# RWKV cross-attention and a 64-expert layer on one core: routing and residual work moved between engines

## The chip, the cores and the metric

One core of one Trainium2 chip runs the whole program as a single launch. The metric is the device time of that launch in microseconds (us), as the median of several runs. The engines are named as in the profile: PE is TensorE's matmul, DVE is VectorE, ACT is ScalarE, POOL is GpSimd, SP is SyncE. They run side by side, each takes its own instructions strictly in order, and semaphores tie them together.

## The reference

```
x: 8 sequences of 256 tokens, 512 channels; ctx: the same shape
k = layernorm(x);  v = ctx
wkv scan over the tokens (per channel):           w = -exp(decay), u = time_first
    ww = u + k_t;  q = max(pp, ww)
    y_t = (exp(pp-q)*aa + exp(ww-q)*v_t) / (exp(pp-q)*bb + exp(ww-q))
    q2 = max(pp+w, k_t);  aa, bb, pp = exp(pp+w-q2)*aa + exp(k_t-q2)*v_t, ..., q2
x = x + y
h = layernorm(x)
scores = softmax(h @ gate.T)                      64 experts
keep the 3 best of 8 groups of experts, then the 6 best experts of what is kept
pos = rank of each choice in its expert's queue, in token order; slot = min(pos, 191)
y  = sum over the 6 choices of weight * expert(token in that slot)   (silu(x Wg) * (x Wu)) Wd
x = x + y + shared expert(h)                      hidden size 704
```

A slot that several tokens share (an expert with more than 192 choices) holds the last of them, and all of them read that one.

## The kernel before

The program has a front stage and an expert stage. The front stage (the first third of the time) is a loop over the 8 sequences. Step `i` does the attention of sequence `i`, and beside it the routing and the shared expert of sequence `j = i-1`; the last pieces of sequence `i-2` end in it too. The steps are written out for 0, 1 and the last, and a hardware loop runs the ones between. After step 7 comes a tail for the routing of the last sequence. It ends in the tables from which tokens are gathered. The expert stage then runs 32 pairs of experts and a final pass; the change doesn't touch it.

Everything on an engine stands in the order in which `step(i)` of that engine's block writes it. Nothing is rearranged, so the order of the work is the order of the code. What matters in a step, with lines of the kernel before:

- DVE: low part of hT (L869); statistics of the next x for the first norm (`bn_stats` L834, `aggregate` L840); row maximum of the logits (L895); scans `bb` (L1042) and `aa` (L1049); `take_y` of sequence i-2, which adds a shared-expert tile from PSUM to the residual (L876); the three products that give y (L1071 to L1076) with `product(0)` in front of them; subtraction of y from x (L1084); `where` (L947), which finds the positions of the six largest scores; `choices` (L959), a 6 x 64 one-hot per token; `chosen` (L965), the sum of the one-hot over the six, which is the mask; the running maximum and three differences (L1014 to L1019), the last of them `d3` with the time-first bonus in it; `last_token` (L977); `position_products` and `positions` (L984, L989), which read the rank of each choice out of a 64-wide row; `one_hot` (L1005), the slots.
- ACT: exponentials for the scan, softmax, `normalise` (L622) for the first norm of the next sequence (tile kn) and the second norm of this one (tile hx, the same buffer), Ln and Exp for the quotient (L659, L661), a table load, then `silu` and `split` of the shared expert, a table load back, and the eviction of hT (L683).
- PE: logits (L1422), `down(j, 0)` of the shared expert (L1358), `slots` (L1385), `up` 0 and 1 (L1346), `down(j-1, 1)`, transposes of kn (L1333), `up` 2, transposes of y (L1406), `up` 3 and 4, `place` (the ranks), `up` 5, transposes of h, and the transposes of the overflow mask (L1376), behind which the next logits wait.
- POOL: the small arithmetic of both norms (`norm`, L451 to L456), `split` (L469), `token_numbers` (L479, L480), `bound` (L496, clamps `d3`), and a DMA that adds the context to x.

`product(m)` is L847 for hidden chunk m; `silu(m)` on ACT (L599) goes ahead of it and `split(m)` (L607 on ACT, L469 on POOL) behind it. `down` waits for all six splits. ACT's `silu(0)` stands behind the first norm, Ln, Exp and a table load, and DVE's `product(0)` waits for it.

## Time and profile before

| what | value |
|---|---|
| median of 3 runs | 1164.49 us (1162.45 to 1165.27) |
| the profiled execution | 1165.93 us, its span 1164.3 us |
| mean granted TensorE clock | 0.952 |
| PE busy | 1023.6 us, 88% of the span |
| DVE busy | 927.0 us, 80% |
| ACT busy | 710.8 us, 61% |
| POOL busy | 569.8 us, 49% |

The span runs from the first to the last instruction of the profiled execution; the 1.6 us around it are start and end. Busy shares are means over stages with different limits. A timeline row has the start, the duration, the engine, the line, the operation and its tiles, and in brackets how long the engine stood idle before it and what ended that idle time.

### The profile page before, as it was taken

How to read it: one execution, taken by the hardware profiler on the slowest of the kernel's cores; microseconds unless marked ns; L12 is line 12 of the kernel's file. 1: busy time of each engine (PE TensorE's matmuls, PEld its weight loads, DVE VectorE, ACT ScalarE, POOL GpSimd, SP SyncE). 2: the span in 40 equal slices, each digit the busy share in tenths (PEclk: the TensorE clock that was granted, in tenths of full speed). 3: DMA queues.
4: the chain of work that ended last, by engine and by line, in shares of the span. 5: the costliest groups of instructions: out<-in, count | busy, mean ns of one | idle time of the engine just before them, and what ended most of it. 6: DMA issues, size and time to landing. Idle time of an engine off the chain costs nothing.

```text
span 1164.3 us, 19837 instructions
## 1 busy us (share of the span) xinstructions
PE 1023.6 (88%) x6227; PEld 939.6 (81%) x6227; DVE 927.0 (80%) x1433; ACT 710.8 (61%) x1103; POOL 569.8 (49%) x649
## 2 busy tenths in 40 slices
PE   0467697697699889999999999999999999999965
PEld 0366686686688789999999999999999999999942
DVE  6899989989987568878878878878878888887733
ACT  2644434444433258778778778878878877877720
POOL 5544525525514424555555555465555466466340
PEclk9988898898999989999999999999999999999987
DMA  8202112212112568999999999999999999999639
GB/s 291 69 25 73 57 36 74 74 36 56 56 19 89 194 213 253 285 270 271 270 272 273 271 278 263 278 273 265 267 282 269 268 279 268 269 271 274 146 53 310
DMA packets 83323, 228.26 MB, mean 196 GB/s; under 512 B 11232, under 2 KB 11360, under 8 KB 83168
## 3 DMA queue, kind: packets, MB, share of 16 engines
q1 hardware_dynamic: 58688, 168.85, 43.7%
q0 software_dynamic: 24608, 59.08, 23.2%
q8 instruction: 14, 0.23, 0.1%
q14 instruction: 13, 0.11, 0.0%
HBM read 188.22 MB, written 39.67 MB: 196 GB/s over the span
## 4 chain that ended last, share of the span: by engine, by line
PE 79%; DVE 11%; issue 3%; ACT 3%; POOL 2%; DMA 1%; DVEq 0%; SPq 0%; POOLq 0%; ACTq 0%
PE bank L1476 21%; PE bank L1489 14%; PE bank L1518 11%; PE bank L1520 8%; PE bank L1358 6%; PE bank L1346 6%; PE bank L1466 2%; PE bank L1422 2%; DVE pp L1014 1%; PE bank L1557 1%; PE bank L1498 1%; PE bank L1467 1%; DVE d L1019 1%; DVE mask L965 1%; PE bank L1385 1%
## 5 line engine op out<-in xcount | busy, mean ns | idle before, releaser
L555 POOL DMA_INDIRECT y_rows<-rows,si x128 | 224.5, 1754 | 290.9 <-issue 214.7
L1476 PE MATMUL bank<-whi_gu,xp 128*128 128x352 f32 x1024 | 262.0, 328 | 0.0
L1149 DVE TENSOR_TENSOR wlo_gu<-raw_gu,whi_gu 128x1408 fp32r<-128x1408 f32 x126 | 203.9, 1619 | 31.3 <-ACT whi_gu L706 31.3
L1476 PEld LDWEIGHTS bank<-whi_gu,xp 128*128 128x128 f32 x1024 | 181.2, 189 | 0.0
L706 ACT ACTIVATE whi_gu<-raw_gu 128x1408 fp32r<-128x1408 f32 x126 | 170.2, 1376 | 0.8
L1489 PE MATMUL bank<-whi_gu,xp 128*128 128x352 f32 x512 | 166.1, 327 | 3.0 <-DVE xp L1232 3.0
L1489 PE MATMUL bank<-wlo_gu,xp 128*128 128x352 f32 x512 | 165.8, 325 | 0.0
L1476 PE MATMUL bank<-wlo_gu,xp 128*128 128x352 f32 x512 | 165.4, 323 | 0.0
L1518 PE MATMUL bank<-whi_d,hp 128*128 128x512 f32 (+1 forms) x384 | 156.6, 408 | 2.1 <-DVE rows L1270 2.1
L541 POOL DMA_INDIRECT xg<-hx_rows,gi x96 | 104.3, 1087 | 49.8 <-POOL gi L537 29.2
L1346 PE MATMUL bank<-hT_hi,sgu_hi 128*128 128x256 f32 (+1 forms) x384 | 113.3, 295 | 9.5 <-DVE th L847 8.9
L1346 PE MATMUL bank<-hT_lo,sgu_hi 128*128 128x256 f32 (+1 forms) x384 | 109.8, 286 | 0.0
L1346 PE MATMUL bank<-hT_hi,sgu_lo 128*128 128x256 f32 (+1 forms) x384 | 109.8, 286 | 0.0
L469 POOL TENSOR_TENSOR shid_lo<-th,shid_hi 128x256 fp32r<-128x256 f32 (+1 forms) x46 | 36.2, 793 | 141.5 <-ACT shid_hi L607 141.0
L1254 DVE SCALAR_TENSOR_TENSOR xall<-xall,wcol,bank 128x352 f32<-128x352 f32 x64 | 37.2, 581 | 81.8 <-ACT xall L738 81.8
L1489 PEld LDWEIGHTS bank<-whi_gu,xp 128*128 128x128 f32 x512 | 97.4, 190 | 4.6 <-DVE xp L1232 3.2
L1489 PEld LDWEIGHTS bank<-wlo_gu,xp 128*128 128x128 f32 x512 | 97.4, 190 | 1.4
L1476 PEld LDWEIGHTS bank<-wlo_gu,xp 128*128 128x128 f32 x512 | 96.9, 189 | 0.0
L1518 PEld LDWEIGHTS bank<-whi_d,hp 128*128 128x128 f32 (+1 forms) x384 | 72.8, 190 | 16.5 <-issue 2.5
L738 ACT ACTIVATE xall<-bank 128x352 f32<-128x352 f32 x64 | 29.8, 465 | 85.6 <-PE bank L1476 85.6
L1346 PEld LDWEIGHTS bank<-hT_hi,sgu_hi 128*128 128x128 f32 (+1 forms) x384 | 71.6, 186 | 12.6 <-DVE th L847 11.8
L1224 DVE TENSOR_TENSOR wlo_d<-raw_d,whi_d 128x1024 fp32r<-128x1024 f32 x64 | 77.8, 1216 | 0.8 <-ACT whi_d L714 0.8
(211 smaller groups left out, 2542.6 us busy)
## 6 DMA issues: line engine op xcount, KB each, us to landing
raw_gu<-in_wgu SPq DMA_DIRECT2D x126, 704.0 KB, 5.6
raw_d<-in_wd SPq DMA_DIRECT2D x64, 512.0 KB, 4.3
raw_d<-in_wd SPq DMA_DIRECT2D x64, 192.0 KB, 5.5
xall<-in_x SPq DMA_DIRECT2D x8, 512.0 KB, 3.8
v<-in_ctxv SPq DMA_DIRECT2D x8, 512.0 KB, 3.3
xall<-in_ctxt POOLq DMA_DIRECT2D x8, 512.0 KB, 5.7
hx_rows<-kn SPq DMA_DIRECT2D x8, 512.0 KB, 2.8
y_rows<-xall SPq DMA_DIRECT2D x8, 512.0 KB, 3.0
```

The source lines that it names most:

```text
L541: pool.indirect_dma_start(out=xg[s][:, h, :], out_offset=None, in_=hx_dram[:, :], in_offset=bass.IndirectOffsetOnAxis(ap=gi[s][h][:, :], a ...
L555: pool.indirect_dma_start(out=y_dram[:, :], out_offset=bass.IndirectOffsetOnAxis(ap=si[s][h][:, :], axis=0), in_=from_rows, in_offset=None ...
L706: nc.scalar.activation(whi_gu[s][:, n * k:n * (k + 1), :], raw_of(e, s)[:, n * k:n * (k + 1), :], ACT.Copy).then_inc(S["whi_gu_done"], 1)
L1149: V.tensor_tensor(wlo_gu[s][:, n * k:n * (k + 1), :], raw_of(e, s)[:, n * k:n * (k + 1), :], whi_gu[s][:, n * k:n * (k + 1), :].bitcast(F3 ...
L1224: V.tensor_tensor(wlo_d[s][:, 0:2, :], raw_d[s][:, 0:2, :], whi_d[s][:, 0:2, :].bitcast(F32), ALU.subtract)
L1254: V.scalar_tensor_tensor(hid[s], sil[0], wcol[of][:, s:s + 1], GA[:, 1, 0:M], ALU.mult, ALU.mult).then_inc(S["hida_done"], 1)
L1346: r = mm(UP[m % 2][0:w, q * SEQ:(q + 1) * SEQ], a[:, k, q * MS + m0:q * MS + m0 + w], z[:, k, :], start=(k == 0 and n == 0), stop=(k == DC ...
L1358: r = mm(DN[:, :], a[0:w, m, t * P:(t + 1) * P], z[0:w, m, :], start=(m == 0 and n == 0), stop=(m == len(SC) - 1 and n == 2))
L1476: r = mm(GA[:, q, 0:M], part_a(xp[of], P, k, s, half), w[s][:, k, q * M:(q + 1) * M], start=(k == 0 and n == 0), stop=(k == DC - 1 and n = ...
L1489: r = mm(GB[:, h, 0:M], part_b(xp[of], P, k, s), w[s][:, k, h * M:(h + 1) * M], start=(k == 0 and n == 0), stop=(k == DC - 1 and n == 1))
L1518: mm(RA[:, :], part_a(hp, w, c, s, half), wt[s][0:w, c, :], start=(c == 0 and n == 0), stop=(c == len(MC) - 1 and n == 2))
L1520: r = mm(RB[:, :], part_b(hp, w, c, s), wt[s][0:w, c, :], start=(c == 0 and n == 0), stop=(c == len(MC) - 1 and n == 1))
```

## The change

Six things are moved or rewritten in the front stage.

1. The first norm. DVE's `bn_stats` and `aggregate` of x go. ACT runs over the two tiles twice: a copy with an accumulated sum (`first_sums`), then a square with the negative mean as bias and an accumulated sum (`first_squares`). POOL turns the sums into the mean between the two, and into scale and shift after them (`norm_first`).
2. The residual addition of the shared expert. DVE's two `take_y` go. ACT copies the tile from PSUM to a buffer, and POOL adds it to the residual (`add_y`). In the tail DVE still adds the last ones.
3. The time-first bonus. `d3` becomes one subtraction on DVE; POOL adds the bonus and takes the minimum with 40, in four instructions (`bound`).
4. Routing. The six largest are no longer found by position. `match_replace` overwrites them, and what was overwritten is the mask. The rank matmul carries the expert's number too (64 times the rank plus the number), so that six maxima over the masked codes give both; three small instructions take them apart. The one-hot of the choices is built from that, later in the step.
5. `token_numbers` goes from POOL to ACT, one step later, and `slots` with it: on PE it stands behind `down(j-1, 1)` of the next step, with the two operands exchanged, so that 12 matmuls of 192 columns stand for 24 of 128.
6. The transposes of the overflow mask move with `slots`. The logits no longer wait for them or for their eviction.

At the end of the tail two small matmuls (`ids`) put the two halves of the table together, and PE waits in front of them for two copies on DVE.

```diff
...
+            def norm_first(n, k):
+                pool.wait_ge(S["xsum_ready"], n + 1)
+                hold(pool)
+                nc.gpsimd.tensor_scalar(nmean1[:, :], xsum[:, :], -1.0 / D, None, ALU.mult).then_inc(S["nmean1_ready"], 1)
+                pool.wait_ge(S["xsq_ready"], n + 1)
+                hold(pool)
+                nc.gpsimd.tensor_scalar(ve[:, :], xsq[:, :], 1.0 / D, EPS, ALU.mult, ALU.add).then_inc(S["pool_step"], 1)
+                pool.wait_ge(S["pool_step"], 9 + 2 * k + 1)
+                nc.gpsimd.tensor_tensor(rstd1[:, :], ve[:, :], mhalf[:, :], ALU.pow).then_inc(S["pool_step"], 1)
+                pool.wait_ge(S["pool_step"], 9 + 2 * k + 2)
+                nc.gpsimd.tensor_tensor(shift1[:, :], nmean1[:, :], rstd1[:, :], ALU.mult).then_inc(S["rstd1_ready"], 1)
...
+            def add_y(j, t):
+                pool.wait_ge(S["y_copied"], NT * j + t + 1)
+                xt = xall[:, bass.ds(NT * j + t, 1), :].rearrange("p a d -> p (a d)")
+                nc.gpsimd.tensor_tensor(xt, xt, yrow, ALU.add).then_inc(S["y_evac"], 1)
...
-                nc.gpsimd.tensor_scalar(d3[:, :, :], d3[:, :, :], FAR, NEG, ALU.min, ALU.max).then_inc(S["d3_ready"], 1)
+                for g in range(DC):
+                    r = nc.gpsimd.tensor_scalar(d3[:, g, :], d3[:, g, :], ufirst[:, g:g + 1], FAR, ALU.add, ALU.min)
+                r.then_inc(S["d3_ready"], 1)
...
+                    norm_first(i + 1, 2 * i + 1)
...
+                if has_two_before(i):
+                    add_y(i - 2, 0)
                 if some:
                     split(i - 1, 0)
+                if has_two_before(i):
+                    add_y(i - 2, 1)
+                if some:
                     split(i - 1, 1)
...
+            def take_y(j, t):
+                act.wait_ge(S["down_done"], NT * j + t + 1)
+                act.wait_ge(S["zero_out"], 96)
+                if any_yet(NT * j + t):
+                    act.wait_ge(S["y_evac"], NT * j + t)
+                nc.scalar.activation(yrow, DN[:, :], ACT.Copy).then_inc(S["y_copied"], 1)
...
+            def first_sums(n):
+                act.wait_ge(S["x_in"], 16 * (n + 1))
+                hold(act)
+                for t in range(NT):
+                    c = nc.scalar.activation(kn[:, t, :], xall[:, bass.ds(NT * n + t, 1), :].rearrange("p a d -> p (a d)"),
+                                             ACT.Copy, accum_out=xsum[:, t:t + 1])
+                c.then_inc(S["xsum_ready"], 1)
+            def first_squares(n):
+                act.wait_ge(S["nmean1_ready"], n + 1)
+                hold(act)
+                for t in range(NT):
+                    c = nc.scalar.activation(kn[:, t, :], xall[:, bass.ds(NT * n + t, 1), :].rearrange("p a d -> p (a d)"),
+                                             ACT.Square, bias=nmean1[:, t:t + 1], accum_out=xsq[:, t:t + 1])
+                c.then_inc(S["xsq_ready"], 1)
...
+                if has_two_before(i):
+                    token_numbers(i - 2)
...
+                    first_sums(i + 1)
+                    first_squares(i + 1)
+                if has_two_before(i):
+                    take_y(i - 2, 0)
+                if not last:
                     normalise(i + 1, kn, rstd1, shift1, "rstd1_ready", "kn_ready")
...
+                if has_two_before(i):
+                    take_y(i - 2, 1)
+                    overflow(i - 2)
...
-                if some:
-                    overflow(i - 1)
...
+            def bounds(j):
                 dve.wait_ge(S["route_step"], ROUTE_STEPS * j + 10)
+                V.tensor_copy(v8[:, :, TOPK:8], tmp[:, :, EXP:EXP + 2]).then_inc(S["route_step"], 1)
+            def taken(j):
+                dve.wait_ge(S["route_step"], ROUTE_STEPS * j + 11)
                 hold(dve)
                 for t in range(NT):
-                    r = V.max_index(i8[:, t, :], v8[:, t, :], tmp[:, t, :])
+                    r = V.match_replace(out=left[:, t, :], in_to_replace=v8[:, t, :], in_values=tmp[:, t, :], imm_value=GONE)
                 r.then_inc(S["route_step"], 1)
...
+            def chosen(j):
+                dve.wait_ge(S["route_step"], ROUTE_STEPS * j + 12)
+                V.tensor_scalar(maskb[:, :, :], left[:, :, 0:EXP], STAY, None, ALU.is_lt).then_inc(S["mask_ready"], 1)
...
+                dve.wait_ge(S["pos_done"], j + 1)
+                V.tensor_tensor(code[:, :, :], pos, maskb[:, :, :], ALU.mult).then_inc(S["route_step"], 1)
...
+                for t in range(NT):
+                    r = V.max(c8[:, t, :], code[:, t, :])
+                r.then_inc(S["route_step"], 1)
+            def code_parts(j):
+                dve.wait_ge(S["route_step"], ROUTE_STEPS * j + 16)
+                V.tensor_scalar(posel[:, :, :], c8[:, :, 0:TOPK], -(EXP + 1) / 2.0, 1.0 / EXP, ALU.add, ALU.mult).then_inc(S["route_step"], 1)
+                dve.wait_ge(S["route_step"], ROUTE_STEPS * j + 17)
+                V.tensor_scalar(posel[:, :, :], posel[:, :, :], ROUND, -ROUND, ALU.add, ALU.add).then_inc(S["route_step"], 1)
+                dve.wait_ge(S["route_step"], ROUTE_STEPS * j + 18)
+                V.scalar_tensor_tensor(i6[:, :, :], posel[:, :, :], -float(EXP), c8[:, :, 0:TOPK], ALU.mult, ALU.add).then_inc(S["route_step"], 1)
...
-                V.tensor_reduce(mask[:, :, :], eq6[:].rearrange("p t j e -> p t e j"), AX.X, ALU.add).then_inc(S["route_step"], 1)
...
-                V.tensor_copy(maskb[:, :, :], mask[:, :, :]).then_inc(S["mask_ready"], 1)
...
-                for t in range(NT):
-                    r = V.tensor_tensor(pe6[:, t], eq6[:, t], pos[:, t, :].unsqueeze(1).to_broadcast([P, TOPK, EXP]), ALU.mult)
-                r.then_inc(S["route_step"], 1)
...
-                V.tensor_reduce(posel[:, :, :], pe6[:], AX.X, ALU.add).then_inc(S["route_step"], 1)
...
-                for g in range(DC):
-                    r = V.scalar_tensor_tensor(d3[:, g, :], kb[:, g, 1:PAD], ufirst[:, g:g + 1], pp[:, g, 0:SEQ], ALU.add, ALU.subtract)
-                r.then_inc(S["a_ready"], 1)
+                V.tensor_tensor(d3[:, :, :], kb[:, :, 1:PAD], pp[:, :, 0:SEQ], ALU.subtract).then_inc(S["a_ready"], 1)
...
-                    dve.wait_ge(S["x_in"], 16 * (i + 2))
-                    hold(dve)
-                    bn_stats(i + 1, 0)
-                    bn_stats(i + 1, 1).then_inc(S["stats_step"], 1)
                 route(row_maximum)
-                if not last:
-                    aggregate(mv1, "stat1", 2 * i + 2)
...
-                if has_two_before(i):
-                    take_y(i - 2, 0)
...
-                route(where)
+                route(bounds)
                 dve.wait_ge(S["wkv_step"], WKV_STEPS * i + 3)
                 hold(dve)
                 bn_stats(i, 0)
                 bn_stats(i, 1).then_inc(S["stats_step"], 1)
-                route(where_float)
-                aggregate(mv2, "stat2", 2 * i + 2 if last else 2 * i + 3)
+                route(taken)
+                aggregate(mv2, "stat2", i + 1)
                 route(product, 2)
-                route(choices)
                 route(chosen)
                 route(gate_weights)
...
                 route(last_token, 0)
                 route(last_token, 1)
-                if has_two_before(i):
-                    take_y(i - 2, 1)
-                route(position_products)
+                route(codes)
                 route(product, 5)
-                route(positions)
+                route(chosen_codes)
+                route(code_parts)
+                route(choices)
...
+            dve.wait_ge(S["lastr_done"], 1)
+            V.tensor_scalar(tz[:, :, :], ids, 0.0, None, ALU.is_equal)
+            V.tensor_scalar(tval[:, :, :], ids, -1.0, None, ALU.add).then_inc(S["table_step"], 1)
...
-                for h, n in enumerate(SLOTS):
-                    for t in range(NT):
-                        for k in range(TOPK):
-                            r = mm(TAB[h][0:n, 0:2 * EXP], slot1h[:, t, k, h * SA:h * SA + n], val1h[:, t, k, :],
-                                   start=(is_first(j) and t == 0 and k == 0), stop=(is_last(j) and t == NT - 1 and k == TOPK - 1))
+                for t in range(NT):
+                    for k in range(TOPK):
+                        r = mm(TAB[:, :], val1h[:, t, k, :], slot1h[:, t, k, :],
+                               start=(is_first(j) and t == 0 and k == 0), stop=(is_last(j) and t == NT - 1 and k == TOPK - 1))
...
                 if has_two_before(i):
                     down(j - 1, 1)
+                    overflow(j - 1)
+                    slots(j - 1)
...
-                if some:
-                    overflow(j)
                 pe.wait_ge(S["hT_ready"], i + 1)
-                if some:
-                    pe.wait_ge(S["ovfT_ready"], i)
...
                     down(j, 0)
-                    slots(j)
...
```

How the orders differ. On DVE, step 1, from the subtraction of y to the running maximum. Before:

```order
L1084 TENSOR_TENSOR xall<-xall,bank 128x512 x2
L947 MAX_INDEX i<-v,tmp 128x8 x2
L834 BN_STATS st<-xall 128x6 x2
L952 CAST i<-i 128x12
L840 BN_AGGR mv<-st 128x2 x2
L847 TENSOR_TENSOR th<-th,bank 128x256
L959 TENSOR_TENSOR eq<-iota_e,i 128x384 x2
L965 TENSOR_REDUCE mask<-eq 128x128
L969 CAST maskb<-mask 128x128
L972 TENSOR_TENSOR gw<-mask,tmp 128x128
L847 TENSOR_TENSOR th<-th,bank 128x256
L1014 SCALAR_TENSOR_TENSOR pp<-wrep,kb 128x1028
```

After the change:

```order
L1156 TENSOR_TENSOR xall<-xall,bank 128x512 x2
L1020 COPY v<-tmp 128x2x2
L908 BN_STATS st<-xall 128x6 x2
L1027 MATCH_REPLACE left<-v,tmp 128x66 x2
L914 BN_AGGR mv<-st 128x2 x2
L921 TENSOR_TENSOR th<-th,bank 128x256
L1032 TENSOR_SCALAR maskb<-left 128x128
L1038 SCALAR_TENSOR_TENSOR gw<-left,tmp 128x128
L921 TENSOR_TENSOR th<-th,bank 128x256
L1097 SCALAR_TENSOR_TENSOR pp<-wrep,kb 128x1028
L1099 TENSOR_TENSOR e1b<-pp 128x4x256
```

The reduction to the mask (L965), its cast and the one-hot (L959) no longer stand ahead of the running maximum; the copy of two bounds and `match_replace` are new, and `d3` is one row.

On DVE, step 1, behind the running maximum to the slots. Before:

```order
L977 SCALAR_TENSOR_TENSOR lastt<-mask,tokid,lastt 128x64 x2
L984 TENSOR_TENSOR pe<-eq,bank 128x384 x2
L847 TENSOR_TENSOR th<-th,bank 96x256
L989 TENSOR_REDUCE posel<-pe 128x12
L993 SCALAR_TENSOR_TENSOR ovf<-bank,gw 128x128
L997 TENSOR_TENSOR cum<-cum,maskb 128x64 x2
L1005 TENSOR_SCALAR slot1h<-iota_c,posel 128x192 x12
L1009 TENSOR_SCALAR tokid<-tokid 128x2
```

After the change:

```order
L1050 TENSOR_TENSOR code<-bank,maskb 128x128
L921 TENSOR_TENSOR th<-th,bank 96x256
L1056 MAX c<-code 128x8 x2
L1062 TENSOR_SCALAR posel<-c 128x12
L1064 TENSOR_SCALAR posel<-posel 128x12
L1066 SCALAR_TENSOR_TENSOR i<-posel,c 128x12
L1073 TENSOR_TENSOR eq<-iota_e,i 128x384 x2
L1079 SCALAR_TENSOR_TENSOR ovf<-bank,gw 128x128
L1083 TENSOR_TENSOR cum<-cum,maskb 128x64 x2
L1091 TENSOR_SCALAR slot1h<-iota_c,posel 128x192 x12
```

Six short rows and the one-hot (L1073) take the place of the wide products, the wide reduction and the token update.

On ACT, a step of the loop, from the softmax to the first silu, compute rows alone (`val1h` rows are `token_numbers`, `zrow` is the buffer of `take_y`; the second of two tiles is left out where it stands apart). Before:

```order
L629 ACTIVATE ex,ssum<-bank,nmx 128x64 x2
L651 ACTIVATE e<-d 128x1024
L622 ACTIVATE kn<-xall,shift,rstd 128x512
L659 ACTIVATE e1b<-e 128x4x256
L661 ACTIVATE e1b<-e1b 128x4x256
L663 ACT_TABLE_LOAD
L599 ACTIVATE th<-bank 128x256
```

After the change:

```order
L678 ACTIVATE ex,ssum<-bank,nmx 128x64 x2
L687 ACTIVATE val1h<-eq,pid 128x6x64
L688 ACTIVATE val1h<-eq,tileno 128x6x64
L713 ACTIVATE e<-d 128x1024
L663 ACTIVATE kn,xsum<-xall 128x512
L671 ACTIVATE kn,xsq<-xall,nmean 128x512 x2
L638 ACTIVATE zrow<-bank 128x512
L654 ACTIVATE kn<-xall,shift,rstd 128x512 x2
L726 ACTIVATE e1b<-e 128x4x256
L728 ACTIVATE e1b<-e1b 128x4x256
L730 ACT_TABLE_LOAD
L622 ACTIVATE th<-bank 128x256
```

Token numbers, sums, squares and a copy of y now stand ahead of the Ln (L726), and so ahead of the first silu.

## Rows read from the trace of the kernel before

**Rows 1.** Chain that ended last, in order of time: start us, us, what.

```profile
97.11 3.65 PE bank L1422 x16
...
186.84 3.64 PE bank L1422 x16
...
231.42 3.65 PE bank L1422 x16
...
320.25 3.65 PE bank L1422 x16
...
343.51 1.09 PE bank L1406 x8
...
358.19 2.03 PE bank L1422 x16
```

**Rows 2.** Timeline, TensorE, one loop step: start us, us, instruction [idle before it <- releaser].

```profile
185.81 0.47 PE L1376 MATMUL bank<-ident,ovf 128*128 128x128 f32 x1 [7.25 <-DVE ovf L993]
...
195.64 1.63 PE L1385 MATMUL bank<-val1h,slot1h 128*128 128x128 bf16 x24
...
210.94 1.04 PE L1406 MATMUL bank<-ident,e 128*128 128x128 f32 x8
```

**Rows 3.** Timeline, VectorE: one loop step, and the table code of the tail.

```profile
191.15 0.27 DVE L895 TENSOR_REDUCE nmx<-bank 128x2 f32<-128x128 f32 x1
...
195.95 0.69 DVE L876 TENSOR_TENSOR xall<-xall,bank 128x512 f32 x1 [2.14 <-PE bank L1358]
...
206.06 0.41 DVE L847 TENSOR_TENSOR th<-th,bank 128x256 f32<-128x256 f32 x1
...
208.86 1.23 DVE L1076 SCALAR_TENSOR_TENSOR e<-e,d 128x1024 f32<-128x1024 f32 x1
...
212.20 1.28 DVE L1084 TENSOR_TENSOR xall<-xall,bank 128x512 f32 x2 [1.51 <-PE bank L1406]
...
215.69 1.02 DVE L959 TENSOR_TENSOR eq<-iota_e,i 128x384 bf16<-128x384 f32 x2
...
216.75 1.56 DVE L965 TENSOR_REDUCE mask<-eq 128x128 f32<-128x768 bf16 x1
...
226.00 0.40 DVE L847 TENSOR_TENSOR th<-th,bank 96x256 f32<-96x256 f32 x1
...
385.30 0.29 DVE L1186 COPY tabs<-bank 128x128 f32<-128x128 f32 x1 [0.41 <-PE bank L1385]
```

**Rows 4.** Groups of VectorE by line, front stage: total busy, mean ns.

```profile
L1019 DVE SCALAR_TENSOR_TENSOR d<-kb,ufirst,pp 128x256 f32<-128x256 f32 x32 | 14.8, 521 | 0.0
...
L947 DVE FIND_INDEX8 i<-v,tmp 128x8 uint32<-128x64 f32 x16 | 3.3, 219 | 0.0
```

**Rows 5.** Timeline, ScalarE: start of the kernel and one loop step.

```profile
29.55 1.52 ACT L622 ACTIVATE kn<-xall,shift,rstd 128x512 f32<-128x512 f32 x2 [6.08 <-POOL shift L456]
...
191.67 0.19 ACT L629 ACTIVATION_READ_ACCUMULATOR ex<-bank,nmx 128x1 f32 x1
...
201.54 1.06 ACT L659 ACTIVATE e1b<-e 128x1024 f32<-128x1024 f32 x1 [4.87 <-DVE e L1056]
...
203.72 1.28 ACT L663 ACT_TABLE_LOAD   x1
...
228.16 1.08 ACT L683 ACTIVATE hT<-bank 128x512 f32<-128x512 f32 x2
```

**Rows 6.** Groups of ScalarE by line, whole kernel: total busy, mean ns.

```profile
L766 ACT ACTIVATE rows<-bank 128x512 f32<-128x512 f32 x64 | 38.3, 599 | 54.9 <-PE bank L1520 54.9
...
L641 ACT ACTIVATE e1b<-e1b,wdec 128x256 f32<-128x256 f32 x32 | 13.6, 504 | 3.7 <-DVE e1b L1016 3.7
```

**Rows 7.** Timeline, GpSimd: steps 0, 1 and 3.

```profile
48.45 5.30 POOL L496 TENSOR_SCALAR d<-d 128x1024 f32<-128x1024 f32 x1 [1.73 <-DVE d L1019]
...
63.60 2.72 POOL L454 TENSOR_TENSOR rstd<-ve,mhalf 128x2 f32<-128x2 f32 x1
...
222.67 2.60 POOL L480 TENSOR_SCALAR val1h<-eq,tileno 128x384 bf16<-128x384 bf16 x1
```

217 lines of the change are left out of this document (111 added, 106 removed).

## The prediction

> **What bounds the kernel now.** I read the chain of waits first, from the start to the expert stage. Logits (L1422) stand in it once per step, at 97.11 and at 320.25 us, five steps apart [rows 1]: 223.14 / 5 = 44.63 us a step. The expert stage isn't touched, so what the change is worth is what these steps, the start and the tail become.
>
> Next, one loop step on every engine: logits at 186.84 and 231.42 [rows 1], y transposed at 210.94 [rows 2]. That cuts the step in two.
> - First half, logits to y, 24.10 us. PE has no long idle in it. DVE waits 2.14 us for a shared-expert tile [rows 3] and ACT 4.87 us for DVE [rows 5]: PE bounds this half.
> - Second half, y to the next logits, 20.48 us. The idle in front of the overflow transposes is 7.25 us, ended by DVE [rows 2]. DVE subtracts y (212.20), makes choices and mask, scans, and reaches `product(4)` at 226.00 [rows 3]. ACT takes hT at 228.16 for 1.08 us [rows 5], so hT is there at 229.24, and the logits still wait until 231.42, for the overflow mask. DVE bounds this half.
>
> **The second half after the change.** Between the subtraction and `product(4)` go the mask reduction, 1.56 [rows 3], the choices, 1.02 (moved behind) [rows 3], index search with its loads and two casts, about 0.8 (two searches of 0.22, the rest of that size) [rows 4], and three of the four bonus rows: 4 x 0.52 = 2.08 becomes one of about 1.2, the price of an equally large row, 1.23 [rows 3, 4]; less their overlap of 0.1 each that is 0.7. Added: bounds 0.2, two `match_replace` 0.5 (priced as the search, 0.22, and its load, over 66 columns), the mask as one short row 0.2. Sum 1.6 + 1.0 + 0.8 + 0.7 - 0.9 = 3.2 us less, so `product(4)` comes 10.6 and not 13.8 us behind the subtraction. From `product(4)` to hT ready it is 229.24 - 226.00 = 3.24 us as before [rows 3, 5]. Then the logits go: the 2.18 us from 229.24 to 231.42 are gone. Second half 20.48 - 3.2 - 2.1 = 15.2. Bounds: if `match_replace` costs 1 us each it is 16.7; nothing makes it much shorter, since the scan, the differences and the statistics that are left in it are as long as before.
>
> **The first half after the change.** PE's own part stays about 24: 12 matmuls for 24, 1.63 [rows 2], save some 0.4 and the overflow transposes, 0.47 [rows 2], come in. But a second chain gets longer. DVE comes to the row maximum late, as the short routing rows and the choices now lie behind `product(4)`: last token 1.0, codes 0.25, product 0.3, maxima 0.4, three parts 0.6, choices 1.0, overflow and counts 0.5, slots 2.15, hT 1.2, row maximum 0.25, together 7.7; and `product(4)` is 3.3 + 0.1 us ahead of the logits, 0.4 long. So the maximum ends at logits + 4.7 to 5.0 (before: 191.42 - 186.84 = 4.6 [rows 3]). From there, each waiting for the one before:
> - softmax 0.6;
> - token numbers on ACT, four of 384 elements with one pointer. ACT's rows give 0.50 for 256 with one pointer and 0.60 for 512 without [rows 6], so 0.6 each, 0.5 with the overlap: 2.0;
> - the exponential that follows, 1.05;
> - sums, two rows of 0.6 [rows 6] with a read of the accumulator, 0.19, half of it overlapped [rows 5]: 1.4;
> - POOL, mean: 0.5;
> - squares, 1.6;
> - POOL, three small rows: 3.1 (below);
> - normalise, 1.5 [rows 5].
> That is 11.75, so Ln can start at about logits + 16.7; before it started at 201.54 - 186.84 = 14.7 [rows 5]. Ln, Exp and the table load take 3.46 (201.54 to the load's end at 205.00), silu 0.4, `product(0)` and the three products of y 4.03 (206.06 to 210.09) [rows 3, 5], 8.1 with hand-overs: y at logits + 24.8. DVE, freed of both `take_y`, of its 2.14 us wait and of the statistics, stands idle about 4 us in front of `product(0)`: most of the work taken off it buys nothing here. The first half becomes 24.8, 0.7 longer, with ACT and POOL as its bound.
>
> The POOL term is the open one. Alone, such rows take about 0.2, 0.7 and 0.2 us, 1.2 with hand-overs; beside VectorE's scan the power took 2.72 us [rows 7]. I let each of the four (mean; variance, power, shift) wait out what is left of the DVE row that it meets, the end of a scan for the first and rows of 1.2 us for the others: 0.5 and 3.1. Bounds 1.4 and 10 (four scans of 2.3 waited out) for both together.
>
> The Trainium skill ("SBUF — State Buffer", section "Who interferes with whom") has it that a DVE instruction with two SBUF inputs and a GpSimd instruction that reads SBUF exclude each other, for the whole instruction, whoever starts first. The 2.72 us row agrees. By it the bonus on POOL speaks against the change: four reads stand where one stood, each can be shut out, and `add_y` can shut DVE out. A kernel in which that happens every step is the second rival below, whose time is worked out there from rows.
>
> **Edits that I cost at nothing.** `bound` (four rows, 1.5 to 10 us by the 128x384 row that took 2.60 [rows 7]): its result is needed 11 us later, and `split(4)`, `split(5)` behind it have 3 us before `down` waits for them. If that cover is gone PE's half grows. `add_y`, two rows of 1.5 to 3 us: POOL is idle there. The copy of y, 0.6 [rows 6], stands in POOL's shadow for the first tile and behind the k eviction for the second. `slots` a step later: nobody waits for it.
>
> **Sum.**
> - Loop: 24.8 + 15.2 = 40.0 a step, 4.6 less, five steps: -23.1.
> - Step 1: second half shortened by 5.3; but ahead of it the first-norm chain is as late as before, and DVE's low parts stand in it: -4.2.
> - Last step: no norm of a next sequence and no running maximum. Its first half was 343.51 - 320.25 = 23.3 us of PE [rows 1] and stays; of the second, 14.7, the mask no longer holds `up(5)`: -1.4.
> - Start: the first norm needs sums, mean, squares, power in a row with nothing beside them: +2.7. In step 0 the same again ahead of the normalise at 29.55, which waited 6.08 us for POOL already [rows 5]; and the four bonus rows meet DVE's scans (the single clamp took 5.30 us in step 0's second half [rows 7]), and the exponential and the sums wait for them: +2.8. Together +5.5; bounds 3 and 9.
> - Tail: PE waits for two copies of the table, 0.3 and 0.2 with hand-overs [rows 3], and one more product: +0.9.
>
> -23.1 - 4.2 - 1.4 + 5.5 + 0.9 = -22.3 us, on the profiled 1165.93 (span 1164.3, 1.6 around it): 1143.6. The median shown is 1.4 below that execution, so 1142.2 in its terms.
>
> **Rivals.**
> 1. POOL's hops are cheap and PE bounds the first half. For it: before, POOL's norm took 3.3 us and hid. Against: the rows of 2.72. With 1.4 for all of POOL the ACT chain gives 22.6, and PE's 23.7 decides. Then 38.9 a step and +3.5 at the start: 1142.2 - 5.5 - 2 = 1134.7.
> 2. POOL's hops are dear, 6.5 us instead of 3.6, as rows of 2.72 suggest: 42.9 a step, start +7: 1142.2 + 14.5 + 1.5 = 1158.
> 3. GpSimd becomes the bound and the kernel gets slower. `bound` at 4 x 2.6 us ends 6.3 us behind the logits; the two splits, then at 1.5 each, end at + 9.4, and `down(j, 0)`, which could start at + 3.65, waits 5.7 us; PE carries it through to y: 29.8 + 15.2 = 45.0 a step; start +9, the norm hops another 3 us: about 1170. It decides from 4.6 us of new waiting per step on. Against: POOL's rows in that place meet one-input DVE rows mostly.
> 4. The gain is there but as much is lost again, about 1164.
>
> **How the numbers follow.** The forecast has 0.52, rival 1 0.19, rival 2 0.18, rival 3 0.07, rival 4 0.04. The forecast's own range is 1137 to 1149. 8 in 10: 1132 to 1156, which leaves out the slow end and half of rival 2. What a measurement of this kernel can tell from no change is about 0.3%, 3.5 us. Faster 0.89, same 0.04, slower 0.07.
>
> **What would show it.** Step by step in the profile after: logits every 40 us; no wait of TensorE for an overflow mask ahead of them; DVE idle about 4 us ahead of `product(0)`, ended by the silu; ACT waiting for POOL's shift; `product(4)` some 10.6 us behind the subtraction of y; first logits about 5 us later than before. Wrong would be: steps of 43 and more with POOL rows over 2 us in the norm, or `down(j, 0)` waiting for POOL's split; or steps under 39 with DVE not idle; or a start that loses more than 9 us.

## The result, and the profile after it

| | before | after |
|---|---|---|
| median | 1163.8 us (1162.45 to 1165.27, 4 runs) | 1154.61 us (1151.8 to 1155.44, 4 runs) |
| profiled execution | 1165.93 us, span 1164.3 | 1151.8 us, span 1150.2 |
| first logits (start of the matmuls) | 51.47 | 60.09 |
| loop step, mean of five | 44.63 | 41.75 |
| last logits | 358.19 | 347.76 |
| first expert matmul | 408.72 | 397.23 |

The ratio is 0.9917, 95% interval 0.9894 to 0.9939: 9.2 us off the median, for a forecast of 22.3 less. The profiled execution of the changed kernel is the fastest of its four, that of the kernel before is longer than all four of its own, and 2.6 of the 14.1 us between the two profiled ones lie in the expert stage, which wasn't touched; they stay unexplained. So the number to explain is the 11.5 us that the front stage lost, 408.72 - 397.23, where 22.3 were expected.

The page of the changed kernel, its span and its busy times:

```profile
span 1150.2 us, 19774 instructions
PE 1017.2 (88%) x6151; PEld 935.3 (81%) x6151; DVE 896.8 (78%) x1372; ACT 753.6 (66%) x1211; POOL 566.8 (49%) x647
```

TensorE's timeline, the logits of steps 0, 1, 3, 4, 6 and 7 and the y transposes of step 4, then the tail (start us, us, instruction, idle before it and what ended it):

```profile
60.09 3.68 PE L1485 MATMUL bank<-gate_sb,hT 128*128 128x64 f32 x16 [1.18 <-ACT hT L753]
...
101.22 3.68 PE L1485 MATMUL bank<-gate_sb,hT 128*128 128x64 f32 x16 [3.58 <-ACT hT L753]
...
184.82 3.53 PE L1485 MATMUL bank<-gate_sb,hT 128*128 128x64 f32 x16 [3.57 <-ACT hT L753]
...
210.95 1.09 PE L1473 MATMUL bank<-ident,e 128*128 128x128 f32 x8 [0.82 <-DVE e L1148]
...
226.66 3.67 PE L1485 MATMUL bank<-gate_sb,hT 128*128 128x64 f32 x16 [3.58 <-ACT hT L753]
...
309.98 0.77 PE L1485 MATMUL bank<-gate_sb,hT 128*128 128x64 f32 x5 [3.58 <-ACT hT L753]
...
347.76 0.66 PE L1485 MATMUL bank<-gate_sb,hT 128*128 128x64 f32 x4 [2.30 <-ACT hT L753]
...
392.74 0.41 PE L1534 MATMUL bank<-ident,xg 128*128 128x128 f32 x2 [0.19 <-DMA xg<-hx_rows,gi]
...
397.23 0.66 PE L1557 MATMUL bank<-whi_gu,xp 128*128 128x352 f32 x1 [2.98 <-DVE xp L1294]
```

The logits answer to [rows 1], the y transposes to the last row of [rows 2]. The overflow wait of 7.25 us is gone; what ends last ahead of the logits is now ScalarE's hT, and TensorE idles 3.58 us for it. The step shown is 26.13 us to y (24.10 before) and 15.71 from y to the logits (20.48 before).

VectorE's timeline of that step, which answers to [rows 3]:

```profile
190.52 0.28 DVE L969 TENSOR_REDUCE nmx<-bank 128x2 f32<-128x128 f32 x1
...
206.52 0.42 DVE L921 TENSOR_TENSOR th<-th,bank 128x256 f32<-128x256 f32 x1 [3.06 <-ACT th L622]
...
212.41 1.29 DVE L1156 TENSOR_TENSOR xall<-xall,bank 128x512 f32 x2 [0.92 <-PE bank L1473]
...
218.89 1.73 DVE L1099 TENSOR_TENSOR e1b<-pp 128x1024 f32<-128x1024 f32 x1
220.54 1.76 DVE L1100 TENSOR_TENSOR e2b<-kb,pp 128x1024 f32<-128x1024 f32 x1
222.22 1.21 DVE L1101 TENSOR_TENSOR d<-kb,pp 128x1024 f32<-128x1024 f32 x1
223.36 0.41 DVE L921 TENSOR_TENSOR th<-th,bank 96x256 f32<-96x256 f32 x1
...
227.99 3.25 DVE L1091 TENSOR_SCALAR slot1h<-iota_c,posel 128x192 bf16<-128x192 bf16 x12
231.16 1.28 DVE L943 TENSOR_TENSOR hT_lo<-bank,hT_hi 128x512 fp32r<-128x512 f32 x2
```

VectorE idles 3.06 us ahead of product 0, then works without a gap over 0.2 us from the subtraction (212.41) to the next row maximum (232.35). ScalarE at the start and in the same step, for [rows 5]:

```profile
31.34 1.06 ACT L713 ACTIVATE e<-d 128x1024 f32<-128x1024 f32 x1 [7.24 <-POOL d L515]
...
38.10 1.52 ACT L654 ACTIVATE kn<-xall,shift,rstd 128x512 f32<-128x512 f32 x2 [1.59 <-POOL shift L482]
...
201.24 1.52 ACT L654 ACTIVATE kn<-xall,shift,rstd 128x512 f32 x2 [2.64 <-POOL shift L482]
202.66 1.04 ACT L726 ACTIVATE e1b<-e 128x1024 f32<-128x1024 f32 x1
```

GpSimd, for [rows 7]: the bonus at the start, the norm's power, and the bonus in the step:

```profile
23.90 7.41 POOL L515 TENSOR_SCALAR d<-d,ufirst 128x256 f32<-128x256 f32 x4 [7.47 <-DVE d L1101]
...
199.03 1.81 POOL L480 TENSOR_TENSOR rstd<-ve,mhalf 128x2 f32<-128x2 f32 x1
...
223.65 4.85 POOL L515 TENSOR_SCALAR d<-d,ufirst 128x256 f32<-128x256 f32 x4 [2.43 <-DVE d L1101]
228.47 1.41 POOL L495 TENSOR_TENSOR shid_lo<-th,shid_hi 96x256 fp32r<-96x256 f32 x2
```

The view that says most is the chain that ended last, in this step (start us, us, what):

```profile
189.40 1.20 DVE hT_lo L943 x2
...
191.93 0.61 ACT val1h L688
...
194.50 1.23 ACT kn L663 x4
...
199.03 1.81 POOL rstd L480
...
202.76 0.96 ACT e1b L726
...
210.95 1.11 PE bank L1473 x8
...
216.65 2.22 DVE pp L1097
...
229.18 1.32 DVE slot1h L1091 x5
```

In [rows 1] the chain passed through the logits. In this step it doesn't. It goes round in three links: from VectorE's row maximum over ScalarE and GpSimd to Ln; from Ln over product 0 and y to VectorE's subtraction; and from there through VectorE's unbroken run to the next row maximum. TensorE is in it only with the y transposes. The starts of these three rows cut a step of any of the kernels into links that add up. For the kernel before it is a cut for comparison only: there the chain left VectorE at its overflow row (230.06), 17.86 us behind the subtraction, and went through the overflow transposes, the logits and TensorE's work up to y.

| kernel | row maximum to Ln | Ln to subtraction | subtraction to row maximum | this step | mean of five | first logits |
|---|---|---|---|---|---|---|
| before | 10.39 | 10.66 | 23.52 | 44.57 | 44.63 | 51.47 |
| forecast | 12.0 | 9.4 | 18.6 | 40.0 | 40.0 | 57 |
| after | 12.14 | 9.75 | 19.94 | 41.83 | 41.75 | 60.09 |
| bonus on VectorE | 12.15 | 9.85 | 20.27 | 42.27 | 42.10 | 57.21 |
| no bonus, clamp only | 12.14 | 9.75 | 19.83 | 41.72 | 41.78 | 54.91 |
| first norm on VectorE | 9.12 | 9.26 | 21.11 | 39.49 | 39.85 | 54.27 |
| sums early | 8.87 | 10.33 | 19.95 | 39.15 | 40.08 | 60.09 |
| bonus in ScalarE's bias | 12.42 | 9.74 | 18.78 | 40.94 | 40.89 | 54.32 |
| residual addition on VectorE | 11.04 | 9.78 | 20.28 | 41.10 | 41.08 | 60.09 |
| overflow ahead of the logits | 12.15 | 9.40 | 19.95 | 41.50 | 41.64 | 60.09 |
| hT ahead of split 4 | 12.15 | 9.75 | 19.95 | 41.85 | 41.95 | 60.13 |
| one-hot rows in the idle | 12.23 | 9.27 | 18.33 | 39.83 | 40.01 | 60.09 |

The forecast's row is its own terms in this cut: 11.75 from the end of the row maximum, 0.25 for the row itself; 8.1 to y and 1.3 to the subtraction [rows 2, 3]; and what is left of 40.0.

### The profile page after: what moved, and what is told of

It is laid out like the page before. It is cut to its first block, busy times and chain, and to the rows that moved or that the text cites. A ratio compares the mean times of both kernels' runs of the same rounds, so it can differ in the third digit from the quotient of the medians.

```text
span 1150.2 us, 19774 instructions
## 1 busy us (share of the span) xinstructions
PE 1017.2 (88%) x6151; PEld 935.3 (81%) x6151; DVE 896.8 (78%) x1372; ACT 753.6 (66%) x1211; POOL 566.8 (49%) x647
## 4 chain that ended last, share of the span: by engine, by line
PE 67%; DVE 12%; ACT 7%; issue 6%; POOL 4%; DMA 2%; DVEq 0%; POOLq 0%; ACTq 0%; SPq 0%
PE bank L1544 21%; PE bank L1557 14%; PE bank L1586 11%; PE bank L1588 7%; PE bank L1534 2%; PE bank L1408 2%; PE bank L1423 2%; PE bank L1625 1%; DVE pp L1097 1%; DMA y_rows<-rows,si 1%; DVE slot1h L1091 1%; PE bank L1535 1%; PE bank L1566 1%; DVE e2b L1100 1%; POOL rstd L480 1%
## 5 line engine op out<-in xcount | busy, mean ns | idle before, releaser
L495 POOL TENSOR_TENSOR shid_lo<-th,shid_hi 128x256 fp32r<-128x256 f32 (+1 forms) x46 | 42.2, 921 | 88.9 <-ACT shid_hi L630 88.9
```

What stands on the lines that cost most here:

```text
L495: nc.gpsimd.tensor_tensor(shid_lo[0:w, m, :], th[0:w, m, :], shid_hi[0:w, m, :].bitcast(F32), ALU.subtract).then_inc(S["split_done"], 1)
```

## The experiments

All start from the changed kernel. Each time is given as a ratio to the kernel before, run on the same chip; the changed kernel stands at 0.9917. Theory A was that GpSimd's four bonus rows are the miss, since they slow what VectorE does beside them; theory B, that ScalarE's chain with the first norm in it sets the step whatever the bonus does. Theory C came out of the first four runs.

**Bonus back on VectorE.**
```
-   V.tensor_tensor(d3, kb[.., 1:PAD], pp[.., 0:SEQ], ALU.subtract)
+   for g in range(DC):
+       V.scalar_tensor_tensor(d3[:, g], kb[:, g, 1:PAD], ufirst[:, g:g + 1], pp[:, g, 0:SEQ], ALU.add, ALU.subtract)
...
-   for g in range(DC): nc.gpsimd.tensor_scalar(d3[:, g], d3[:, g], ufirst[:, g:g + 1], FAR, ALU.add, ALU.min)
+   nc.gpsimd.tensor_scalar(d3, d3, FAR, NEG, ALU.min, ALU.max)
```


> The bonus goes back into the vector engine's four rows and GpSimd only clamps, in one instruction; all else as changed. Theory A (the four pointer-scalar rows on GpSimd slow what VectorE does beside them, and the clamp's end is late at the start): the twelve one-hot rows fall from 3.25 to about 2.25 us, the two differences of the running maximum from 1.73 and 1.76 to about 1.43 and 1.21, VectorE pays 0.9 back for the bonus, so the loop step goes from 41.84 to about 40.9; the clamp at the start falls from 7.4 us to 1 to 2 and the first logits come about 4 us earlier; in all about 1154.6 - 10 = 1145. Theory B (the scalar engine's chain of token numbers, sums and squares with GpSimd's hops sets the first half, whatever the bonus does): the one-hot rows may speed up, but the step stays within 0.3 us of 41.84 and only the start gains, about 1151.

**No bonus.** Only the second half of that edit; the bonus is left out of the computation.

> The bonus is left out of the computation; GpSimd only clamps, in one instruction of 1024 elements. It prices the four rows on GpSimd by themselves, without what VectorE would pay. Theory A: as with the bonus on VectorE, and 0.9 us a step less in the second half, so a step of about 40.0 (the forecast's own) and about 1139. Theory B: step within 0.5 of 41.84, about 1150.

Measured: 1154.7 us, ratio 0.9913 (0.9898 to 0.9928), and 1149.48 us, 0.9863 (0.9844 to 0.9881). Steps of 42.10 and 41.78. Theory A is right that the bonus costs at the start (2.9 and 5.2 us, for about 4) and that the one-hot rows get shorter without it, and falls on the step. Theory B has both steps, but not the time of the first, 1151: the bonus back on VectorE comes out like the changed kernel, as its step is 0.35 us longer and its start 2.9 shorter. VectorE in the kernel without the bonus, around the clamp:

```profile
218.11 1.05 DVE L1042 SCALAR_TENSOR_TENSOR lastt<-maskb,tokid,lastt 128x64 f32<-128x64 bf16 x1
219.32 0.65 DVE L1042 SCALAR_TENSOR_TENSOR lastt<-maskb,tokid,lastt 128x64 f32<-128x64 bf16 x1 [0.16 <-DVE lastt L1042]
...
222.56 0.81 DVE L1081 TENSOR_TENSOR cum<-cum,maskb 128x64 bf16<-128x64 bf16 x2
223.28 2.26 DVE L1089 TENSOR_SCALAR slot1h<-iota_c,posel 128x192 bf16<-128x192 bf16 x12
```

The one-hot rows are down from 3.25 to 2.26. But the clamp of 1.04 us (at 218.05) falls on the first last-token row, and GpSimd's two splits of the shared expert, 0.72 us each (at 219.17 and 222.37), fall on the second and on the counts: 1.70 us of last-token rows for 0.79 in the changed kernel, and 0.81 of counts for 0.49. The run is 19.83 for 19.94. In the loop four bonus rows cost VectorE no more than one clamp in the same place. And the two differences still take 1.73 and 1.76: the bonus isn't what slows them.

What the four bonus rows did to the one-hot rows is read from the rows of the changed kernel, VectorE and GpSimd:

```profile
228.53 0.73 DVE L1091 TENSOR_SCALAR slot1h<-iota_c,posel 128x192 bf16<-128x192 bf16 x1
228.47 0.72 POOL L495 TENSOR_TENSOR shid_lo<-th,shid_hi 96x256 fp32r<-96x256 f32 x1
...
229.18 0.77 DVE L1091 TENSOR_SCALAR slot1h<-iota_c,posel 128x192 bf16<-128x192 bf16 x1
229.15 0.73 POOL L495 TENSOR_TENSOR shid_lo<-th,shid_hi 96x256 fp32r<-96x256 f32 x1
```

Two of the twelve take as long as the split beside them, against about 0.26 us with nothing on GpSimd. That is nearly all of the lost microsecond. The last bonus row ended at 228.50, and the one-hot rows beside it took 0.26 to 0.40 us; the bonus lengthened the one-hot rows mainly by pushing the two splits back onto them.

**First norm back on VectorE**, with the statistics ahead of the row maximum as in the kernel before.
```
+   bn_stats(i + 1, 0)
+   bn_stats(i + 1, 1).then_inc(S["stats_step"], 1)
    route(row_maximum)
+   aggregate(mv1, "stat1", 2 * i + 2)
...
-   first_sums(i + 1)
-   first_squares(i + 1)
```


> The first norm's statistics go back to VectorE's bn_stats and aggregate ahead of the row maximum; bonus, routing and residual addition as changed. Theory A: the norm on ScalarE is worth what the forecast said; VectorE gets 1.5 us back before the row maximum, and the step is equal or longer (41.8 to 43.3), 1155 to 1163, less 3 at the start. Theory B: ScalarE loses 2.7 us of sums and squares and both GpSimd hops (0.87 and 2.64 us of idle), Ln follows the e sum of VectorE; the first half falls by 2 to 3 us although the row maximum is 1.5 late, step about 39.5, start 3 earlier, about 1140.

**Sums early.**
```
+   first_sums(i + 1)
    softmax_exp(i - 1)
...
-   first_sums(i + 1)
    first_squares(i + 1)
```


> ScalarE takes the sums of the first norm ahead of the softmax exponential, where it idles 2.27 us before the row maximum; nothing else moves. Theory A: the first half is set by VectorE's late row maximum, and what ScalarE does between is hidden from then on by 1 us at most; step 41.3 or more, about 1152. Theory B: 1.3 us of sums and 0.87 us of idle leave the chain from the row maximum to Ln (11.86 to about 9.7), step about 39.7, about 1142; the start does not change.

Measured: 1138.39 us, ratio 0.9771 (0.9757 to 0.9785), and 1141.67 us, 0.9799 (0.9785 to 0.9812). Both as theory B has it, in steps of 39.85 and 40.08. With the norm on VectorE its run is 1.2 longer, and the first link 3.0 shorter. ScalarE with the sums early:

```profile
187.68 0.31 ACT L678 ACTIVATE ex<-bank,nmx 128x64 f32<-128x64 f32 x1 [1.03 <-DVE nmx L973]
...
196.24 1.05 ACT L730 ACTIVATE e1b<-e 128x1024 f32<-128x1024 f32 x1
```

The wait for the row maximum has gone from 2.27 to 1.03 us, since the sums sit in it, and Ln follows the softmax by 8.56 us; the same edge is 202.66 - 190.83 = 11.83 in the changed kernel. ScalarE's order is what the norm's move was paid with. Of the 3.3 us that the first link loses here the mean step gains only 1.7: the second link gets longer, and the chain that ended last runs through the logits and TensorE's work up to y again (141.17 to 167.08), as in the kernel before. So does that of the kernel with the norm on VectorE (254.40). At some 40 us a step TensorE is the next bound.

**The bonus in ScalarE's bias**, no GpSimd row at all; the bound of the exponent moves to the running maximum.
```
+   V.scalar_tensor_tensor(d3, pp[.., 0:SEQ], -30.0, kb[.., 1:PAD], ALU.max, ALU.subtract)
...
-   nc.scalar.activation(e1, d3, ACT.Exp)
+   for g in range(DC): nc.scalar.activation(e1[:, g], d3[:, g], ACT.Exp, bias=ufirst[:, g:g + 1], scale=-1.0)
```


> No GpSimd instruction in the bonus at all: VectorE writes max(running maximum, -30) - k in one instruction, and ScalarE's exponential takes scale -1 and the bonus as its bias, in four instructions (1.7 us for the 1.05 of now). The overflow bound sits on the running maximum instead of on the difference. Theory C (GpSimd takes about its own microsecond of VectorE's time from whichever rows run beside it, one clamp as much as four bonus rows, and gives it back nowhere): last-token rows 0.5 and 0.3, one-hot rows 2.25, row maximum 4.9 to 5.1 us after the logits start for the 5.98 of now; ScalarE pays 0.65 back ahead of Ln; step 41.75 - 0.9 + 0.65 = 41.4, start 5 to 6 us earlier, about 1147. Rival: the row maximum is late for another reason (VectorE's order), stays at 5.9, step 42.4, about 1151.

Measured: 1144.65 us, ratio 0.9831 (0.9812 to 0.9849); steps of 40.89, first logits at 54.32. VectorE, beside the step above:

```profile
176.67 0.27 DVE L1042 SCALAR_TENSOR_TENSOR lastt<-maskb,tokid,lastt 128x64 f32<-128x64 bf16 x1
...
180.29 2.75 DVE L1089 TENSOR_SCALAR slot1h<-iota_c,posel 128x192 bf16<-128x192 bf16 x12
...
184.16 0.28 DVE L967 TENSOR_REDUCE nmx<-bank 128x2 f32<-128x128 f32 x1
```

Of the two, theory C is the one that held, by more than it said (40.9 a step for 41.4): VectorE's run is 1.16 us shorter than in the changed kernel, the row maximum starts 4.52 us behind the logits (179.64) instead of 5.70, and the first link is 0.28 longer, for 0.65 more of exponentials on ScalarE. One-hot rows of 2.25 us it had wrong: they take 2.75, since one of GpSimd's splits (180.93) still falls on them. In these kernels one clamp costs the run about as much as four bonus rows, about a microsecond, and only the kernel with neither is free of it.

**Residual addition back on VectorE**, at its two places of the kernel before; ScalarE's copies and GpSimd's additions go.
```
+   V.tensor_tensor(xt, xt, DN[:, :], ALU.add).then_inc(S["y_evac"], 1)
-   nc.scalar.activation(yrow, DN[:, :], ACT.Copy).then_inc(S["y_copied"], 1)
-   nc.gpsimd.tensor_tensor(xt, xt, yrow, ALU.add).then_inc(S["y_evac"], 1)
```


> The residual additions of the loop go back to VectorE at their old places (one behind the first scan, one behind the last-token rows); ScalarE and GpSimd have none. Theory B (ScalarE's chain ahead of Ln sets the first half): ScalarE's copy of 0.57 sits in the wait for GpSimd's shift and its removal gains nothing; VectorE pays 0.69 twice, of which the second lands ahead of the row maximum: step 41.75 + 0.7 = 42.4, about 1158. Rival (VectorE alone sets the step): + 1.4, 43.1, about 1162.

Measured: 1149.44 us, ratio 0.9863 (0.9847 to 0.9878), step 41.08: 0.7 shorter, where both theories had it longer. The run did lengthen, by 0.34; the first link shortened by 1.1. GpSimd's power:

```profile
197.02 0.72 POOL L480 TENSOR_TENSOR rstd<-ve,mhalf 128x2 f32<-128x2 f32 x1
```

It took 1.81 in the changed kernel, and the 1.09 us between the two are the gain of the first link. The copy of 0.57 us that the edit removes stood in the wait for GpSimd's shift, so it gains nothing by itself. Which VectorE rows the small GpSimd rows meet has changed; why the power came out shorter for it is argued, not shown.

**Overflow transposes ahead of the logits again**, and **hT ahead of split 4**, one edit of order each.
```
    transpose_in(hx, "h_tr")
+   overflow(j)
    pe.wait_ge(S["hT_ready"], i + 1)
```


> TensorE's overflow transpose goes back ahead of the logits of its own step, the table products stay in the next step. VectorE's overflow row ends about 1.0 us after the logits start now (227.66 for 226.66). If the transpose ahead of the logits was the wait that set the step before (7.25 us), the logits are held until VectorE is through its routing: step 41.75 + 1.2 = 43, about 1162. Rival (the gain of the second half came from the shorter row of routing instructions alone): 41.75 + 0.2 at most, about 1155.

```
    silu(i - 1, 5)
+   <hT evacuation>
    split(i - 1, 4)
    nc.scalar.preload_act_table_set(LOGS)
-   <hT evacuation>
```


> ScalarE evacuates the transposed h (feeds the logits) right behind the last silu, ahead of split 4, which waits 1.09 us for VectorE's product behind the three differences, and of the table load of 1.28. First theory (the second half ends in ScalarE's split wait and table load): the logits start 2.0 to 2.5 us earlier behind the y transposes (15.7 to about 13.4); but VectorE's row maximum then comes later behind the logits by as much, because VectorE's one-hot rows do not move: step 41.75 - 0.3 = 41.4 at most, about 1152. Rival (PE and ScalarE set the whole step): step 39.6, about 1142.

Measured: 1153.67 us, ratio 0.9897 (0.9882 to 0.9913), and 1154.77 us, 0.9903 (0.9887 to 0.9918): both like the changed kernel within the intervals, steps of 41.64 and 41.95. One edit delays the logits, the other has them 2.4 us earlier behind y. TensorE in the first, then in the second:

```profile
227.03 0.48 PE L1442 MATMUL bank<-ident,ovf 128*128 128x128 f32 x1 [4.63 <-DVE ovf L1079]
```

```profile
188.17 0.80 PE L1424 MATMUL bank<-sd_hi,shid_hi 128*128 128x512 f32 x1 [3.65 <-POOL shid_lo L495]
...
224.35 2.00 PE L1486 MATMUL bank<-gate_sb,hT 128*128 128x64 f32 x16 [1.17 <-ACT hT L751]
```

The overflow wait is back, 4.63 us of it, and the step is no longer. The logits' wait for hT is down to 1.17 us, and the time comes back as a wait of 3.65 for GpSimd's split. The row maximum keeps its pace in both, 19.95 us behind the subtraction. Of the second experiment the first theory is the nearer one, though its 41.4 at most was missed, of the first the rival. The early hT does one thing more: the logits take 2.00 us (224.35) for 3.67 (226.66). The granted clock over them was 1.00, behind an idle of 1.17 us, and 0.50 in the changed kernel, behind one of 3.58: the 2.4 and the 1.2 GHz level. The idle time alone doesn't settle it: with the bonus in ScalarE's bias the logits took 2.45 us (220.58) behind an idle of 3.58.

**One-hot rows in VectorE's idle**, with the table products behind the y transposes.
```
    route(kept_scores)
+   one_hot(i - 2, 0)
+   one_hot(i - 2, 1)
    route(product, 0)
...
-   route(one_hot, 0)
-   route(one_hot, 1)
```


> The twelve one-hot rows leave VectorE's run between the y subtraction and the row maximum and go where VectorE idles 3.06 us, ahead of product 0 of the next step; TensorE's table products follow behind the y transposes. Nothing is left out and no other engine's order changes. If VectorE's unbroken run (20.2 us from the subtraction to the row maximum) is a link of the loop that sets the step: the row maximum comes 2.0 us earlier behind the logits (3.9 for 5.98; the logits themselves end at 3.5), step 41.75 - 1.9 = 39.8, about 1144. Rival (VectorE's run is covered, ScalarE and GpSimd set the step): unchanged, 41.7, about 1154.

Measured: 1147.37 us, ratio 0.9828 (0.9806 to 0.985), step 40.01. VectorE's next row maximum:

```profile
185.51 0.29 DVE L969 TENSOR_REDUCE nmx<-bank 128x2 f32<-128x128 f32 x1 [0.60 <-PE bank L1489]
```

The run was the link: 1.6 us of 3.25 moved are gained, and what stops the gain there is TensorE's end of the logits (granted clock 0.53 over them).

**Combinations.**

> Three edits together: the first norm's statistics on VectorE, the bonus in ScalarE's bias (no GpSimd row for it), and hT evacuated right behind the last silu. Theory (the step is a loop from VectorE's row maximum through ScalarE to Ln, y and back through VectorE's routing; TensorE is the next bound): the first norm alone gave steps of 39.85 with TensorE nearly without idle from the logits to y, and a wait of 3.57 us ahead of the logits; the bonus takes 0.9 off the way to the row maximum and the early hT takes up to 2.3 of the logits' wait, so about 38.2 a step, start 3 us earlier than with the norm alone: about 1126. Rival (TensorE's wait ahead of the logits comes back elsewhere as a wait for GpSimd's splits): 39.5 a step, about 1134.

> The first norm stays on ScalarE with its sums ahead of the softmax; the bonus in ScalarE's bias, hT right behind the last silu, and the residual addition on VectorE. Same theory: sums early gave 40.08, the bonus takes 0.9 off, the residual addition 0.7, until TensorE bounds it: about 38.5 a step, start 5 us earlier than the changed kernel: about 1129. Rival as for the other combination: 39.8, about 1137.

> The combination of the norm on VectorE, the bonus in ScalarE's bias and the early hT, and with it the one-hot rows ahead of product 0 of the next step. In the combination (38.45 us a step) TensorE still waits 1.2 us ahead of the logits, 1.8 for GpSimd's split, 0.5 ahead of the y transposes and 1.0 for a product. If VectorE's run to the row maximum (172.7 of one-hot rows in it) is still a link, the 0.5 ahead of y goes, and no more, because TensorE bounds the rest: 38.0 a step, about 1126. Rival: VectorE has no idle left ahead of product 0 there, so the rows only move and y comes later: 39 to 40, about 1135.

| kernel | median us | ratio | mean step | first logits |
|---|---|---|---|---|
| norm on VectorE, bonus in the bias, early hT | 1129.42 | 0.9692 (0.9674 to 0.9711) | 38.45 | 51.34 |
| sums early, bonus in the bias, early hT, addition on VectorE | 1135.45 | 0.9736 (0.9717 to 0.9754) | 39.41 | 54.34 |
| the first, and one-hot rows ahead of product 0 | 1131.4 | 0.97 (0.9685 to 0.9716) | 38.72 | 51.31 |

The first beats both kernels: 36 us under the one before, some 25 under the changed one. Its TensorE now waits for others as little as this:

```profile
205.66 2.00 PE L1494 MATMUL bank<-gate_sb,hT 128*128 128x64 f32 x16 [1.18 <-ACT hT L748]
...
209.44 0.80 PE L1432 MATMUL bank<-sd_hi,shid_hi 128*128 128x512 f32 x1 [1.79 <-POOL shid_lo L496]
```

The logits take 2.00 us there, at a granted clock of 1.00. How much of the gain is that, and how much the shorter links, no run separates. The first came near its theory (38.2 and 1126), the second near its rival (39.8 and 1137). The third lies between its two cases and gained nothing: VectorE's run got shorter (18.09 for 19.96 us), and from Ln to the subtraction took 11.77 for 9.26, as one-hot rows of 2.24 us that nothing covers stand ahead of product 0.

## Why the prediction was wrong, and where it was right

The forecast had the direction. The time, 1154.6, lies in the range given 8 chances in 10 (1132 to 1156), near its slow end, and outside the forecast's own (1137 to 1149); it is nearer to the 1158 of the second rival. The size was 22.3 us and the front stage gave 11.5. By its own terms:

| term | forecast | measured |
|---|---|---|
| start | +5.5 | +8.6 |
| step 1 | -4.2 | -4.5 |
| five loop steps | -23.1 | -14.4 |
| last step | -1.4 | -0.2 |
| tail | +0.9 | -1.1 |
| sum | -22.3 | -11.5 |

- **The loop, where 8.7 of the 10.8 us are missing.** ScalarE's chain, the part with the most terms, came out at 11.86 us from the end of the row maximum (11.75 forecast), Ln to y at 8.29 (8.1). The step that failed is VectorE's run: `product(4)` 10.95 us behind the subtraction for 10.6, the logits 15.71 behind y for 15.2, and the row maximum's end at logits + 5.98 for 4.7 to 5.0. Its mis-sized terms are the slots, 3.25 for 2.15, and the differences, taken over from before at 1.43 and 1.21, which took 1.73 and 1.76. The slots had been priced at a time with nothing on GpSimd beside them, and the differences at what they took before beside other GpSimd rows. By links: 1.3 of the 1.8 us that the step shown is over 40.0 are in VectorE's run, 0.35 between Ln and the subtraction, 0.14 in ScalarE's link.
- **"Edits that I cost at nothing": `bound`.** The cover was rightly seen for its own result, needed 11.6 us after it starts (223.65, to 193.45 + 41.84); `down(j, 0)` starts behind the logits without a wait in the loop. What had no cover was VectorE. Taking GpSimd out of the bonus shortened VectorE's run by 1.16 of the 1.3 us by which it missed; for the differences no experiment was made, and GpSimd's shift and two splits beside them are only read off. But the rows of the bonus are no dearer there than a clamp in the same place (19.83 against 19.94). In the kernel before, the clamp (227.42 to 228.46) ran beside rows that read PSUM, and the next two splits came at 228.54 and 232.62, on either side of the one-hot rows (from 230.57): their 2.24 us, from which the forecast's 2.15 comes, was a time with nothing on GpSimd. The forecast asked what `bound` delays for its own result, and not onto which VectorE rows it pushes the splits behind it.
- **"Then the logits go: the 2.18 us from 229.24 to 231.42 are gone."** The forecast cut the step at the logits. They were in the chain before; in the changed kernel they have slack on either side, and with the overflow transposes back in their old place the step is 0.1 shorter, not 1.2 longer. The gain came from VectorE's shorter run: 23.52 to 19.94 up to the row maximum, and 17.86 to 14.97 up to the overflow row, where the chain left it before. The second half as cut by the forecast did come near (15.71 for 15.2), but the 2.18 us of the wait that it counts are worth nothing to the step: with the transposes back that half is 17.01 (210.29 to 227.30), and the first half 24.46 (to 251.76) for 26.13. In the experiments in which TensorE bounds the step again, the logits are back in the chain.
- **The first half** was to become 0.7 us longer and is 2.0 longer. That the first norm on ScalarE would make its chain the bound was right in mechanism, and its cost wasn't asked for: undone alone, it makes the step 1.9 us shorter. "Most of the work taken off it buys nothing here" was right: VectorE idles 3.06 us ahead of `product(0)` (about 4 forecast), ended by ScalarE's silu.
- **The residual addition** stood at nothing as well. Undone, it gives 0.7 us a step.
- **The start.** The first norm alone in front cost 3.0 (2.7 forecast): kn is normalised at 13.02 for 10.01. The rest was 2.8 in the forecast and measured 5.6. The exponential of step 0 comes at 31.34 for 22.41, and at 24.92 without the bonus, whose four rows take 7.41 us beside VectorE's two scans where one clamp had taken 1.04. That is the term of the start that was mis-sized. Without the bonus the first logits come 5.2 us earlier.
- **The last step.** The stall for the mask went, as said; hT, behind split 4 and the table load, was as late (2.30 us of wait at 347.76). The forecast asked in the loop what is late next, and not here.
- **The tail** came out 2.0 us better than forecast. 1.6 of them lie in one stretch where the granted clock differs: the first 18 products of the last `down` took 5.96 us before (393.27, granted clock 0.72) and 4.40 after (383.00, granted clock 1.00). Whether the change has a part in that clock isn't shown, and the other 0.4 stay open. Nor was the new routing run by itself: that it carries the loop's gain is read from VectorE's run, 3.6 us shorter, and from the other three parts, each of which undone alone made the step shorter or left it within 0.4 us. The token numbers weren't put back on GpSimd either: their four rows, 191.42 to 193.45, stand in the first link, and what they cost is untested.

The Trainium skill ("SBUF — State Buffer", section "Who interferes with whom") counts `tensor_scalar` among the instructions that can take both port pairs in a fast mode and then exclude GpSimd. That is what the forecast passed over with "POOL's rows in that place meet one-input DVE rows mostly": the one-hot rows are `tensor_scalar` with one tensor input, and the two that ran beside a split took 0.73 and 0.77 us for 0.26. The trace agrees with that sentence of the page.

Of the rivals, the first (cheap hops) and the second (dear hops) both had the wrong quantity: GpSimd's hops were 0.87 and 2.64 us of ScalarE's idle, near the 0.5 and 3.1 of the forecast. That the time fell near the second is luck, as its 42.9 a step were to come from 2.9 us more of hops. The third, `down(j, 0)` held by GpSimd's splits, does occur, with 3.65 us, as soon as the logits come earlier.
